# Norm and V of the next batch at the end of layer 0, its first k and q ahead of the last P V tile of layer 1, and V in a place of its own

## What was changed

Statistics and norm of the next batch are formed by VectorE in the last units of layer 0's attention, from a copy of x loaded into the place of xn (xa), and split into kq and wqk, which are free there. The four V units of the next batch run on TensorE between the last projections, the norm of layer 1 and its K; their weights are loaded into the place of p_odd, and v32 is moved to the place that xin had. In layer 1 x is loaded a second time (xb) and normalized for k and q, whose two units stand ahead of the last P V tile. y is loaded from x by a DMA, and its bias is added with a projection. The row of bias terms goes through a scores bank, and a prologue forms k, q and V of the first batch.

```diff
         xin = at("xin", [P, KT, N], 0)
-        qb = at("qb", [P, 4, N], 0, F32R)
+        v32 = at("v32", [P, MT, C], 0)
         v = at("v", [P, MT, 2 * C], KT * N, F32R)
-        v32 = at("v32", [P, MT, C], KT * N)
-        wp_place = at("wp_place", [P, 2 * KT * C], 2 * KT * N, F32R)
+        qb = at("qb", [P, 4, N], KT * N, F32R)
+        w1_raw = at("w1_raw", [P, KT, 2 * C], KT * N)
+        wv_place = at("wv_place", [P, 2 * KT * C], 2 * KT * N, F32R)
         p_odd = at("p_odd", [P, MT, HALF], 2 * KT * N)
 
         xn = at("xn", [P, 2, KT, N], 3 * KT * N, F32R)
         w_raw = at("w_raw", [P, 4, KT, C], 3 * KT * N)
+        xa = at("xa", [P, KT, N], 3 * KT * N)
+        xb = at("xb", [P, KT, N], 4 * KT * N)
         y = sb("y", [P, KT, N])
...
-        pts = [p_even, p_odd]
+        pts = [p_odd, p_even]
...
-        wvf = pt[:, 0:2 * KT * C].bitcast(F32)
+        nhi = [kq[:, k, :] for k in range(KT)]
+        nlo = [kq[:, KT, :], kq[:, KT + 1, :]] + [wqk[:, l].rearrange("p k n -> p (k n)") for l in range(2)]
...
+            def next_first(k, q):
+
+                sp.wait_ge(s_free[k[0]], k[1] + 2)
+                double_k(0)
+                sp.wait_ge(s_ready[q[0]], q[1] + 1)
+                sp.dma_start(wqkf, WQK_D[1]).then_inc(wqk_in, 16)
...
             with sp.Fori(0, B) as b:
                 following = sp.snap((b + 1) % B)
-                unit = s_unit(b, 0)
-                sp.wait_ge(s_free[unit[0]], unit[1] + 2)
-                double_k(0)
-                unit = s_unit(b, 1)
-                sp.wait_ge(s_ready[unit[0]], unit[1] + 1)
-                sp.dma_start(wqkf, WQK_D[1]).then_inc(wqk_in, 16)
-                sp.wait_ge(w_out, W_OUT)
-                sp.wait_ge(y_out, 16)
+                following_x = x[bass.ds(following, 1)].rearrange("b p k n -> (b p) k n")
+                sp.wait_ge(y_out, b * (16 * KT * NH) + 16)
+                sp.dma_start(y[:], x[bass.ds(b, 1)].rearrange("b p k n -> (b p) k n")).then_inc(y_in, 16)
                 for p in range(PAIRS):
...
-                        sp.dma_start(wqkf, WQK_D[p + 2]).then_inc(wqk_in, 16)
+                        if p < PAIRS - 2:
+                            sp.dma_start(wqkf, WQK_D[p + 2]).then_inc(wqk_in, 16)
+                        else:
+                            sp.dma_start(xa[:], following_x).then_inc(x_in, 16)
...
                 k, n = pv_bank(b, GROUPS0 - 2)
                 sp.wait_ge(o_ready[k], n + 1)
+                sp.dma_start(wv_place[:].bitcast(F32), WV_D).then_inc(wv_in, 16)
+                k, n = pv_bank(b, GROUPS0 - 1)
+                sp.wait_ge(o_ready[k], n + 1)
                 sp.dma_start(pt[:, 0:2 * KT * C].bitcast(F32), M1_D).then_inc(m_in, 16)
-                unit = att(b, UNITS - 1)
-                sp.wait_ge(s_ready[unit[0]], unit[1] + 1)
                 sp.dma_start(pt[:, 2 * KT * C:].bitcast(F32), M2_D).then_inc(m_in, 16)
...
+                unit = next_v(b, MT // 2 - 1)
+                sp.wait_ge(s_ready[unit[0]], unit[1] + 1)
+                sp.dma_start(wqkf, WQK_D[0]).then_inc(wqk_in, 16)
+                spread_inverse(b * R_BATCH + GROUPS0, 0)
+                for c in ORDER1[0]:
+                    store(b, 0, c)
+                unit = s_unit(b, S_P1 - 1)
+                sp.wait_ge(s_ready[unit[0]], unit[1] + 1)
+                sp.dma_start(xb[:], following_x).then_inc(x_in, 16)
+                spread_inverse(b * R_BATCH + GROUPS0 + 1, 1)
+                for c in ORDER1[1][:-1]:
+                    store(b, 1, c)
+                next_first(s_unit(b, S_K0), s_unit(b, S_Q0))
+                store(b, 1, ORDER1[1][-1])
...
+            def next_v_part(unit, m, ks, xs, w, take=True):
+
+                dst = s_take(unit) if take else sps[unit[0]]
+                for h in range(2):
+                    cols = slice((m + h) * P, (m + h + 1) * P)
+                    for k in ks:
+                        for i, (a, l) in enumerate(((0, 0), (0, 1), (1, 0))):
+                            last = mm(dst[:, h * HALF:(h + 1) * HALF], xs[a][k][:, cols], w[:, l, k, :],
+                                      start=k == 0 and i == 0, stop=k == KT - 1 and i == 2)
+                if ks[-1] == KT - 1:
+                    last.then_inc(s_ready[unit[0]], 1)
 
...
-
-                pe.wait_ge(p_vec, 7 + 2 * KT)
-                pe.wait_ge(wqk_in, b * (16 * PAIRS) + 32)
-                channel_unit(s_unit(b, 0), wqk, P, b * (2 * KT))
-                channel_unit(s_unit(b, 1), wqk, 0)
-                pe.wait_ge(wv_in, b * 16 + 16)
-                v_units(b, 2, wbig[0])
+                s_take(att(b, 1))
                 scores0(b, 0)
                 scores0(b, 1)
                 for u in range(UNITS):
...
                 pv0(b, GROUPS0 - 1, 1)
                 for j in range(2):
                     last_projection(b, 0, j, PAIRS - 1)
+                pe.wait_ge(wv_in, b * 16 + 32)
+                pe.wait_ge(gn_lo, applied(b, GN_NEXT) + KT)
+                xs, wv = (nhi, nlo), split_place(wv_place[:])
+                next_v_part(next_v(b, 0), 0, range(KT), xs, wv)
                 for p in (PAIRS - 2, PAIRS - 1):
                     for j in range(2):
                         last_projection(b, 1, j, p)
-
-
-                gn_matmul(b, 1, 0)
-                gn_matmul(b, 1, 1)
+                next_v_part(next_v(b, 1), 2, range(KT), xs, wv)
+                gn_matmul(b, GN_OWN, 0)
+                next_v_part(next_v(b, 2), 4, range(1), xs, wv)
+                gn_matmul(b, GN_OWN, 1)
+                next_v_part(next_v(b, 2), 4, range(1, KT), xs, wv, take=False)
+                next_v_part(next_v(b, 3), 6, range(KT), xs, wv)
                 pe.wait_ge(m_in, b * 32 + 32)
...
                 pv1(1, 1, range(GRP // 2, GRP))
                 pv1(1, 2)
+                pe.wait_ge(wqk_in, b * (16 * PAIRS) + 96)
+                channel_unit(s_unit(b, S_K0), wqk, P, applied(b, GN_AGAIN))
+                channel_unit(s_unit(b, S_Q0), wqk, 0)
                 pv1(1, 3)
...
+
+            def next_hi(b, k):
+
+                act.wait_ge(gn_next, b * KT + k + 1)
+                hi_of(nhi[k], xa[:, k, :], 0.0, gn_hi)
+
+            def next_v_out(unit, n):
+
+                src = filled(unit)
+                nc.scalar.activation(v32[:, 2 * n:2 * n + 2, :], src[:].rearrange("p (m c) -> p m c", m=2),
...
+                    if 0 <= u - U_COEF - 2 < KT:
+                        next_hi(b, u - U_COEF - 2)
...
+                next_v_out(next_v(b, 0), 0)
+                next_v_out(next_v(b, 1), 1)
+                act.wait_ge(gn_coef, b * 2 + (GN_OWN + 1))
+                group_norm(y, GN_OWN)
+                next_v_out(next_v(b, 2), 2)
+                next_v_out(next_v(b, 3), 3)
                 for c in range(KT):
...
+                act.wait_ge(x_in, b * 32 + 48)
+                group_norm(xb, GN_NEXT)
+                qk_hi(s_unit(b, S_K0), 2, BK0, 0)
+                qk_hi(s_unit(b, S_Q0), 0, BQ0, 0)
 
...
                 if kind == "o":
                     dve.wait_ge(o_ready[k], n + 1)
-                    op.tensor_tensor(y[:, c, cols], ops[k][:], y[:, c, cols], ALU.add).then_inc(o_free[k], 1)
+                    if p == 2:
+                        op.scalar_tensor_tensor(out=y[:, c, cols], in0=ops[k][:], scalar=der[:, BO0, c:c + 1],
+                                                in1=y[:, c, cols], op0=ALU.add, op1=ALU.add).then_inc(o_free[k], 1)
+                    else:
+                        op.tensor_tensor(y[:, c, cols], ops[k][:], y[:, c, cols], ALU.add).then_inc(o_free[k], 1)
+                elif kind == "g":
+                    if c:
+                        gn_variance(b, GN_NEXT, EPS0)
+                    else:
+                        gn_deviation(b, GN_NEXT)
...
+            def next_norm(b, u):
+
+                if u == U_STAT:
+                    dve.wait_ge(x_in, b * 32 + 32)
+                if U_STAT <= u < U_MEAN:
+                    n = u - U_STAT
+                    gn_stats(xa, n // NH, n % NH)
+                if u == U_MEAN - 1:
+                    gn_stats(xa, KT - 1, NH - 1)
+                    gn_mean(b, GN_NEXT)
+                if u == U_COEF:
+                    gn_coefficients(b, GN_NEXT, G0, BE0)
+                k = u - U_COEF - 1
+                if 0 <= k < KT:
+                    op.tensor_scalar(xa[:, k, :], xa[:, k, :], gs[:, 8, k:k + 1], gs[:, 9, k:k + 1],
+                                     ALU.mult, ALU.add).then_inc(gn_next, 1)
+                if 0 <= k - 2 < KT:
+                    next_lo(b, k - 2)
+
             def attention0(b):
                 m = b * M_BATCH
                 for u in range(UNITS):
...
-                    if i == GRP - 1:
-                        gn_mean(b, 2)
                     if i == GRP:
-                        gn_variance(b, 2, EPS0)
-                        for c in range(KT):
+                        for c in ORDER1[0]:
                             residual(0, c)
```

(139 more changed lines are left out.)

124 lines of the change are left out of this document (58 added, 66 removed).

## What the kernel has to compute

```python
def _L0_conv_ref(x, gamma, beta, w_qkv, b_qkv, w_proj, b_proj):
    x_norm = group_norm(x, gamma, beta)          # 32 groups
    qkv = jnp.einsum('bchw,oc->bohw', x_norm, w_qkv) + b_qkv[None, :, None, None]
    q, k, v = jnp.split(qkv, 3, axis=1)          # 8 heads
    attn = jax.nn.softmax(jnp.einsum('bhcn,bhcm->bhnm', q, k) * hd ** (-0.5), axis=-1)
    out = jnp.einsum('bhnm,bhcm->bhcn', attn, v)
    proj = jnp.einsum('bchw,oc->bohw', out, w_proj) + b_proj[None, :, None, None]
    return x + proj
...
def _L1_conv_ref(x, gn_gamma, gn_beta, q_w, q_b, k_w, k_b, v_w, v_b, proj_w, proj_b):
    hn = group_norm(x, gn_gamma, gn_beta)
    q, k, v = (conv1x1(hn, w, b).reshape(b, c, h * w) for ...)
    attn = jax.nn.softmax(jnp.einsum('bci,bcj->bij', q, k) * c ** (-0.5), axis=-1)
    out = jnp.einsum('bcj,bij->bci', v, attn).reshape(b, c, h, w)
    return x + conv1x1(out, proj_w, proj_b)
```

## Baseline

| what | value |
|---|---|
| median of 3 runs | 3638.89 us (3637.23 to 3644.45) |
| the profiled execution: time, span | 3636.66 us, 3634.9 us |
| mean granted TensorE clock | 0.975 |
| PE busy | 3429.4 us (94%) |
| DVE, ACT, POOL busy | 1955.7 us (54%), 1517.9 us (42%), 477.8 us (13%) |
| chain that ended last | PE 72%, issue 16%, DVE 7%, ACT 2%, POOL 1% |

### Its profile

One profiled execution on the slowest core, in us unless ns is written; L12 is line 12 of the kernel. 1 busy time (PEld: TensorE's weight loads), 2 busy tenths in 40 slices (PEclk: granted clock), 3 DMA queues, 4 the chain that ended last, 5 costly groups with the idle time before them and its releaser, 6 DMA issues.

```text
span 3634.9 us, 48536 instructions
## 1 busy us (share of the span) xinstructions
PE 3429.4 (94%) x17228; PEld 2557.7 (70%) x17228; DVE 1955.7 (54%) x2856; ACT 1517.9 (42%) x2357; POOL 477.8 (13%) x384
## 2 busy tenths in 40 slices
PE   8998999989999899998999989999899998999988
PEld 6665886658866588665886658766687666876667
DVE  4675336753467534664346744467344663456634
ACT  2654226532365314652146622466124651255512
POOL 0122001220022100221002200022000230002200
PEclk8999999989999899998999989999999998999989
DMA  8223023230232302222022220322203222033211
GB/s 314 47 59 105 1 77 60 48 102 6 71 62 48 100 12 66 64 53 93 15 74 56 53 90 15 86 44 56 87 17 89 56 42 84 25 82 59 42 81 53
DMA packets 149664, 235.75 MB, mean 65 GB/s; under 512 B 83601, under 2 KB 96145, under 8 KB 140689
## 3 DMA queue, kind: packets, MB, share of 16 engines
q1 hardware_dynamic: 149392, 232.22, 23.9%
HBM read 165.83 MB, written 30.70 MB: 54 GB/s over the span
## 4 chain that ended last, share of the span: by engine, by line
PE 72%; issue 16%; DVE 7%; ACT 2%; POOL 1%; DMA 0%; DVEq 0%; ACTq 0%; POOLq 0%; SPq 0%
PE sps L455 17%; PE ops L430 16%; PE ops L512 11%; PE sps L489 11%; PE tps L499 10%; PE sps L430 4%; DVE nmax L947 2%; DVE pt L961 1%; PE tps L430 1%; PE sps L417 1%; DVE bst L859 1%; DVE p_even L953 1%; ACT otmp L708 1%; PE tps L410 1%; ACT pr L685 0%
## 5 line engine op out<-in xcount | busy, mean ns | idle before, releaser
L685 ACT ACTIVATE pr<-sps,nmax 128x1024 f32<-128x1024 f32 x576 | 643.1, 1116 | 610.5 <-DVE nmax L1109 311.3
L947 DVE TENSOR_REDUCE nmax<-sps 128x1 f32<-128x1024 f32 x512 | 624.3, 1219 | 299.4 <-PE sps L489 292.5
L499 PE MATMUL tps<-idn,pr 128*128 128x128 f32 x4608 | 608.0, 273 | 16.9 <-DVE p_even L953 12.6
L499 PEld LDWEIGHTS tps<-idn,pr 128*128 128x128 f32 x4608 | 534.2, 140 | 112.3 <-DVE p_even L953 20.4
L430 PE MATMUL sps<-kq,xn 128*128 128x512 f32 x1536 | 362.8, 393 | 0.0
L455 PE MATMUL sps<-pt,xn 128*128 128x512 f32 x1536 | 351.0, 389 | 0.0
L455 PEld LDWEIGHTS sps<-pt,xn 128*128 128x128 f32 x1536 | 288.2, 188 | 60.3 <-DVE kq L924 0.6
L430 PEld LDWEIGHTS sps<-kq,xn 128*128 128x128 f32 x1536 | 284.8, 188 | 57.4
L430 PE MATMUL ops<-xn,wqk 128*128 128x512 f32 x1152 | 292.0, 400 | 10.3 <-DVE kb L924 10.3
L489 PE MATMUL sps<-kq 128*128 128x512 f32 x1024 | 287.4, 402 | 10.9 <-ACT pr L685 9.2
L489 PE MATMUL sps<-kb,qb 128*128 128x512 f32 x1024 | 293.4, 408 | 0.0
(11 more groups left out here) (119 smaller groups left out, 3647.4 us busy)
## 6 DMA issues: line engine op xcount, KB each, us to landing
rb<-inverse_sums SPq DMA_DIRECT2D x144, 256.0 KB, 4.8
wqk<-wqk_split SPq DMA_DIRECT2D x32, 1024.0 KB, 6.8
pt<-m_split SPq DMA_DIRECT2D x16, 2048.0 KB, 12.7
xin<-in_x SPq DMA_DIRECT2D x9, 2048.0 KB, 7.7
kq<-kq SPq DMA_DIRECT2D x64, 256.0 KB, 4.0
kb<-kb SPq DMA_DIRECT2D x64, 256.0 KB, 4.0
wp<-wp_split SPq DMA_DIRECT2D x32, 512.0 KB, 7.3
out_x<-y SPq DMA_DIRECT2D x64, 256.0 KB, 2.0
```

Source lines behind the costliest of these rows:

```text
L499: last = nc.tensor.transpose(tps[h][:, j * P:(j + 1) * P], pr[:, i % 2, (4 * h + j) * P:(4 * h + j + 1) * P], idn[:])
L685: nc.scalar.activation(pr[:, i % 2, :], sps[unit[0]][:], ACT.Exp, bias=nmax[:, i % 4:i % 4 + 1], accum_out=rsum[:, i // GRP % 2, i % GRP:i ...
L947: op.tensor_reduce(out=nmax[:, i % 4:i % 4 + 1], in_=src[:], axis=AX.X, op=ALU.max, negate=True).then_inc(maxed, 1)
```

## A guess before measuring

TensorE, busy 94%, was taken to bound the kernel. Some 12 us a batch covered less 5 us of new waits, about 7 us times 8 batches, 56 us, less 33.1 us for an extra set: 3615 us, range 3585 to 3645.

## On the chip

Slower: a run takes 0.9% more time than it did.

The changed kernel takes 3672.89 us (median of 4 runs, 3672.13 to 3674.17) against 3639.55 us: a ratio of 1.009, 95% interval 1.0073 to 1.0108. It is slower by 33 us, outside the range that was given.

The account below looks back on a forecast made before the run.

Parts of the forecast that it names:

- the waits for the means and for the first normalized channels: TensorE between the layers: waits of 5.3 and 4.6 us a batch, 9.9 us together, should go under the moved V.
- 2 us of slow matmuls behind them: First 27 matmuls behind the norm: 8.14 us before, 6.2 at 0.228 us each, so about 2 us come back.
- the eviction of the fourth V unit: Before K1, layer 1's merged K, starts: the fourth V unit must be copied out of its bank, 1 us.
- the longest wait, for the addition into y: Between the layers: 7.5 us a batch stay, since the first V unit takes the bank that this addition frees.
- One extra set of k, q and V: Last batch: one more set is computed for a batch that does not follow, costing 33.1 us.
- The forecast's 24 us: Whole kernel: net gain, about 7 us times 8 batches, 56 us, less 33.1 us for the extra set.
- the new waits, 5 us a batch: Estimated cost per batch: V's weights 1.5 us, fourth V eviction 1, copy of k 1.5, norm work in attention 1.
- Norm work of VectorE and ScalarE in the last units of attention: Last head pair: norm work added to these two engines may hold attention up by 1 us a batch.
- The copy of k: Copying k to the other half, covered only by q and one P V tile, costs say 1.5 us a batch.
- The first V unit: Start of V between the layers: its weights land some 1.5 us too late, being loaded where the merged weights were.
- The rival: Three weight loads share the queues, V starts 10 us later every batch: about 3695 us; chance of any slower result 0.18.

## Afterwards

### Why the prediction was wrong

**The main cause.** The change moves V of the next batch into the gap between the layers, and this cover is worth what was forecast and a little more, 13.9 us a batch; but attention became 7.45 us a batch longer (227.78 to 235.23 us), where 1 us had been put, and this and two smaller waits eat the gain, so that a batch takes 445.87 us against 445.12. With nothing gained in the first seven batches, the eighth, which now also forms a set of k, q and V for a batch that does not follow, decides: it grew from 412.18 to 443.54 us, and the kernel from 3639.55 to 3672.89 us.

**What was right.** The forecast said that some 12 us a batch would be covered: the waits for the means and for the first normalized channels (9.9 us) and 2 us of slow matmuls behind them. Between the last projection and K1 the trace shows 8.7 us gained, after 1.3 us for the eviction of the fourth V unit, which had been foreseen at 1 us. In layer 1 3.9 us were gained, 1.7 of them by the first matmuls of K1 at full speed, and 3.2 went to the wait for the copy of k. Before the new waits that is 13.9 us. That the longest wait, for the addition into y, would stay, held too.

**What was near by luck.** One extra set of k, q and V was put at 33.1 us, and the last batch grew by 31.4 us. But by the forecast's own sum that batch gains 7 us besides, so it should have grown by 26; its attention alone grew by 8.75 us, and most of the set, taken out, gave back 14.5 us of the batch. (The forecast's 24 us are rounded too: 12 less 5, times 8, less 33.1 is 22.9.)

**The step that failed: the new waits, 5 us a batch.** Of these 1 us was the eviction of the fourth V unit, which held; the other 4 us measured 13.4 us, as a mean of the first seven batches (the first has no slow start, so the prices below, each where it occurs, add up to a little more):

- Norm work of VectorE and ScalarE in the last units of attention: 1 us forecast, 4.7 us seen. VectorE does the maximum and half of the evictions of each unit; a low part of 1.2 us put in front of them delays the bank that the transposes wait for. With VectorE's eight operations cut to 8 of 1024 columns attention fell by 3.15 us; with the low parts on GpSimd by 2.6 us, and the ratio to the kernel before from 1.009 to 1.0019.
- The start of attention: nothing forecast, 3.25 us seen. Two things lie in it. The larger is the clock: behind the wait for the copy the granted clock fell to 0.50, for some 10 us in four of seven batches and for less in three. The smaller is VectorE: at the turn of its loop its first maximum came 0.35 to 1.5 us after the scores that it needs. With VectorE's program written out without a loop the maximum came at once, and the batches still waited as long for the copy: three kept their clock and reached the first P V tile in 24.85 us (24.7 before the change), two lost it briefly and took 25.3, two lost it for longer and took 26.8 (26.5 to 28.8 with the loop). With the loop kept and idle matmuls in the waits, the clock stayed up and it took 25.2 to 25.8 us; the gain in time of the whole kernel is not clear of its interval. So the clock is worth some 2 us of the 3.25 and the turn about 1, by estimate from these runs; the two go together, since without the late maximum the clock fell in four of the seven batches and not in all. The Trainium skill, "TensorE: Matmul & The Clock Gate", section "What's actually happening", says that the default state of the clock is throttled and that activity releases it. The traces agree: behind the waits of 2.9 to 3.5 us in the changed kernel it fell to 0.50, and where idle matmuls filled them it stayed at 1.00.
- The copy of k: 1.5 us forecast, 3.2 us seen. One addition into y and its store, some 2 us, stand ahead of the copy.
- The first V unit: 1.5 us forecast, 2.7 us seen. V started 1.8 us behind the addition into y, when its weights had landed, and the addition itself ended 0.8 us later than before. With the load of the weights issued some 9 us earlier nothing was won (ratio 1.0099): they landed 3 us sooner, but the addition, on which the bank hangs, ended 2.7 us later, as did the last inverse sums, which it waits for and which were now in the same queues as the load. With the unit in two idle banks and the weights behind the last scores, both causes removed at once, the stage fell from 33.25 to 27.34 us and the kernel to 0.996 of the kernel before.

**The rival.** The forecast's way to a slower kernel, V starting 10 us late in every batch because the loads share the queues, is not what happened: V started 2.5 us behind the time at which the addition freed the bank before the change, a batch lost 0.75 us, and no single wait did it.

**A wait hid another.** With k and q one tile earlier the copy no longer held anything up, and yet only 9 us came back: the start of attention then stood behind the whole of the 3.3 us in which VectorE turned from the last instruction of its loop to the first. Written out without a loop, the same kernel took 27 us less. In the kernel before the turn falls into idle time, and there the same edit changed nothing (ratio 1.0009, 0.9999 to 1.0018). The Trainium skill, "Runtime: NRT & Kernel Launch", section "Instruction fetch mechanics", says that a taken branch to a target outside the two pages that are loaded makes the engine fetch its instructions before it goes on; the runs here show the pause and that it goes with the loop, not that it is the fetch.

**The extra set is not a fixed price.** Cut to 2 matmuls a unit in the last batch, it gave back 13 us by the ratios and 14.5 us in that batch, not the 30 us of its matmuls: much of V there runs under waits that stay.

Not settled: 1.5 us of the loss in attention's last units, behind which ScalarE's high parts may stand; they were not tried alone. Nor why the addition into y came 0.8 us later in the changed kernel.

### What to carry to other kernels

Work moved into a wait covers it only if neither its output bank nor its operands hang on the same event as the wait: ask that of the first piece first. The side work that makes the move possible lands on engines that looked half idle; what counts is how much they have free in one unit of the loop that they are put into (here about 2.8 us a unit, of which VectorE already used 1.9 for a maximum of 1.22 us and an eviction of 0.68), and what stands behind them in program order. And a stage boundary that was covered by the moved work is bare afterwards: the copy and the turn of a loop were there all along, and the clock falls in the waits that they leave. With k and q one tile earlier, VectorE's loop written out, the first V unit in idle banks, the low parts on GpSimd and the last set cut short, the change makes the kernel 1.9% faster than before (ratio 0.9811).

### What the runs showed of the hardware

With k and q one tile earlier, VectorE needed 2.9 to 3.4 us from the last instruction of its loop to the first of the next turn, while TensorE, whose loop turns at the same place, started its scores 0 to 0.9 us behind the last P V tile. A wait of the same length for TensorE (3.2 to 3.6 us) was followed by half the clock in four batches and by full clock in three of the same execution (the changed kernel with VectorE written out). And writing 2 KB of inverse sums, element by element, took 8.7 us from issue to landing in the median of the kernel before and 9.6 us at the end of the batch shown, longer than loading 2 MB of x in 7.7 us (median).
